# Experts of a mixture layer in split fp32r products in place of fp32 ones

## The edit

In both expert stages gate and up are computed as three fp32r products (high x high, high x low, low x high) in place of an fp32 product. ScalarE copies each landed weight part to an fp32r tile (the high part), VectorE subtracts it from the weights (the low part); the turned rows are parted the same way. The first stage has one pair of hi/lo weight tiles (`SPLIT` 1), the second has two. In the second stage (`SPLIT_DOWN`) the down weights and the turned product are parted as well. A slot of the ring is loaded again when its parts are made, not when its product is done (the down part of the first stage excepted). ScalarE now normalises the rows (the table holds -mean x rstd in place of the mean), and in the second stage scales the result. The first stage clears its semaphores by hand and ends with one more barrier. Left out below are the declarations of semaphores and one line of the mixer that follows from the table's new column.

```diff
@@ -105,8 +105,8 @@
 
-    def keep_stats(self, dve, E, mv, rstd):
-        dve.tensor_copy(self.table[:, :, E], mv[:, :, 0])
+    def keep_stats(self, dve, E, shift, rstd):
+        dve.tensor_copy(self.table[:, :, E], shift[:, :])
         dve.tensor_copy(self.table[:, :, E + 1], rstd[:, :])
...
@@ -184,13 +184,13 @@
                 far.close()
-                experts(nc, x_rows, tab1, x1, ring, T, E, D, KD, IN, KI, ident, slot_token, "a")
+                experts(nc, x_rows, tab1, x1, ring, T, E, D, KD, IN, KI, ident, slot_token, "a", 1, False)
             mixer(nc, x1, x2, out_rows, tab2, counts2, group, count_rows, NG, KD, MC, R, PAST, E, D, L, T, mixer_w,
                   w_out, conv_w, conv_b, b_dt, ident, marks, minus_half, gate_sb)
         with WeightRing(nc, moe_w, KD * IN, KI * D, "b") as ring:
             with nc.sbuf_tensor("cnt2", [P, 2, E, P], BF16, side="right") as cnt2:
                 find_slots(nc, T, E, marks, cnt2, counts2, slot_token, ring, "b")
-            experts(nc, x2, tab2, out_rows, ring, T, E, D, KD, IN, KI, ident, slot_token, "b")
+            experts(nc, x2, tab2, out_rows, ring, T, E, D, KD, IN, KI, ident, slot_token, "b", 2, True, last=True)
...
@@ -406,7 +405,7 @@
             def body(s, i, b):
                 def normal(j):
                     act.activation(XN[b][:, j, :], X[b][:, j, :], ACT.Identity,
-                                   bias=shift[b][:, j:j + 1], scale=kept[b][:, j, 1:2])\
+                                   bias=kept[b][:, j, 0:1], scale=kept[b][:, j, 1:2])\
                        .then_inc(xn_made, 1)
 
                 def copy_xt(j):
...
@@ -492,7 +491,7 @@
                         .then_inc(rstd_made, 1)
                     pool.wait_ge(var_made, s * 2 + 2)
                     pool.wait_ge(rstd_made, s + 1)
-                    pool.tensor_tensor(shift[b][:, :], neg_mean[b][:, :], kept[b][:, :, 1], ALU.mult)\
+                    pool.tensor_tensor(kept[b][:, :, 0], neg_mean[b][:, :], kept[b][:, :, 1], ALU.mult)\
                         .then_inc(shift_made, 1)
                 if not early(s):
                     pool.wait_ge(table_made, s - 1)
...
@@ -778,10 +781,14 @@
         zero = sb("zero", [P, 1], F32)
         mark = sb("mark", [P, 2 * RING], F32)
         XN = [sb(f"xn{k}", [P, D], F32) for k in range(2)]
-        XT = [sb(f"xt{k}", [P, KD, P], F32) for k in range(2)]
+        xt_hi = sb("xt_hi", [P, KD, P], F32R)
+        xt_lo = sb("xt_lo", [P, KD, P], F32R)
+        W_hi, W_lo = ([sb(f"w_{name}{k}", [P, 2 * GU + SPLIT_DOWN * KI * D], F32R) for k in range(SPLIT)]
+                      for name in ("hi", "lo"))
         act_g = [sb(f"act_g{k}", [P, IN], F32) for k in range(2)]
         gu = [sb(f"gu{k}", [P, IN], F32) for k in range(2)]
-        guT = [sb(f"guT{k}", [P, KI, P], F32) for k in range(2)]
+        guT = sb("guT", [P, KI, P], F32R if SPLIT_DOWN else F32)
+        guT_lo = sb("guT_lo", [P, KI, P], F32R) if SPLIT_DOWN else None
         result = [sb(f"result{k}", [P, D], F32) for k in range(2)]
         x_ps = psum("x", D)
         gate_ps = psum("gate", IN)
...
@@ -820,6 +831,13 @@
 
             return known(e) and e >= E
 
+        def columns(part):
+            at, n = ring.parts[part]
+            return slice(at, at + n)
+
+        def flat(t):
+            return t[:, :, :].rearrange("p k c -> p (k c)")
+
         @block.sync
         def _(sp):
             def body(i, k, e):
...
@@ -827,7 +845,7 @@
 
                 if known(i) and i == 0:
                     return
-                for part, done in enumerate((gate_done, up_done, down_done)):
+                for part, done in enumerate(w_made if SPLIT_DOWN else (*w_made, down_done)):
                     sp.wait_ge(done, e - RING + 1)
                     ring.load(sp, e, k, part)
             each(sp, body)
...
@@ -875,12 +893,18 @@
 
         @block.vector
         def _(dve):
-            def norm(i, e, k):
-                dve.wait_ge(rows_in[k], i * 16 + 16)
-                wait(dve, x_turned, e - 1)
-                dve.wait_ge(tab_in[k], i * 16 + 16)
-                dve.tensor_scalar(XN[k % 2][:, :], XG[k][:, :], tab[k][:, E:E + 1],
-                                  tab[k][:, E + 1:E + 2], ALU.subtract, ALU.mult).then_inc(xn_made, 1)
+            def low_w(e, k, part):
+                at = columns(part)
+                dve.wait_ge(w_hi_made[part], e + 1)
+                dve.tensor_tensor(W_lo[k % SPLIT][:, at], W[k % RING][:, at], W_hi[k % SPLIT][:, at],
+                                  ALU.subtract)\
+                   .then_inc(w_made[part], 1)
+
+            def low_xt(e):
+                dve.wait_ge(xt_hi_made, e + 1)
+                dve.tensor_tensor(xt_lo[:, :, :].rearrange("p k c -> p (k c)"), x_ps[:, :],
+                                  xt_hi[:, :, :].rearrange("p k c -> p (k c)"), ALU.subtract)\
+                   .then_inc(xt_made, 1)
 
             def mul(e, k):
                 dve.wait_ge(act_made, e + 1)
...
@@ -888,44 +912,104 @@
                 dve.tensor_tensor(gu[k % 2][:, :], act_g[k % 2][:, :], up_ps[:, :], ALU.mult)\
                    .then_inc(gu_made, 1)
 
-            norm(0, 0, 0)
-            norm(0, 1, 1)
-            mul(0, 0)
-
-            def body(i, k, e):
-                if not beyond(e + 2):
-                    norm(i + (k + 2) // RING, e + 2, (k + 2) % RING)
-                if not beyond(e + 1):
-                    mul(e + 1, k + 1)
+            def low_gu(e):
+                dve.wait_ge(guT_made, e + 1)
+                wait(dve, down_done, e)
+                dve.tensor_tensor(flat(guT_lo), gu_ps[:, :], flat(guT), ALU.subtract).then_inc(guT_lo_made, 1)
+
+            def give(e, k):
                 dve.wait_ge(down_done, e + 1)
                 wait(dve, added, (e - 1) * 16)
                 dve.tensor_scalar(result[k % 2][:, :], down_ps[k % 2][:, :],
                                   tab[k][:, bass.ds(e, 1)], None, ALU.mult).then_inc(result_made, 1)
+
+            low_w(0, 0, 0)
+            low_w(0, 0, 1)
+            low_xt(0)
+            mul(0, 0)
+            low_w(1, 1, 0)
+            low_xt(1)
+            low_w(1, 1, 1)
+            if SPLIT_DOWN:
+                low_w(0, 0, 2)
+
+            def body(i, k, e):
+                if SPLIT_DOWN:
+                    low_gu(e)
+                if not beyond(e + 2):
+                    low_w(e + 2, k + 2, 0)
+                    low_xt(e + 2)
+                if not beyond(e + 1):
+                    mul(e + 1, k + 1)
+                if not beyond(e + 2):
+                    low_w(e + 2, k + 2, 1)
+                if SPLIT_DOWN and not beyond(e + 1):
+                    low_w(e + 1, k + 1, 2)
+                if not SPLIT_DOWN:
+                    give(e, k)
             each(dve, body)
 
         @block.scalar
         def _(act):
-            def copy_xt(e, k):
+            def norm(i, e, k):
+                act.wait_ge(rows_in[k % RING], i * 16 + 16)
+                act.wait_ge(tab_in[k % RING], i * 16 + 16)
+                wait(act, x_turned, e - 1)
+                tab_k = tab[k % RING]
+                act.activation(XN[k % 2][:, :], XG[k % RING][:, :], ACT.Identity, bias=tab_k[:, E:E + 1],
+                               scale=tab_k[:, E + 1:E + 2]).then_inc(xn_made, 1)
+
+            def high_w(i, e, k, part):
+                at = columns(part)
+                act.wait_ge(ring.landed[part][k % RING], i * 16 + 16)
+                wait(act, (gate_done, up_done, down_done)[part], e - SPLIT + 1)
+                act.activation(W_hi[k % SPLIT][:, at], W[k % RING][:, at], ACT.Copy)\
+                   .then_inc(w_hi_made[part], 1)
+
+            def high_xt(e):
                 act.wait_ge(x_turned, e + 1)
-                act.activation(XT[k % 2][:, :, :].rearrange("p k c -> p (k c)"), x_ps[:, :], ACT.Copy)\
-                   .then_inc(xt_made, 1)
+                act.activation(xt_hi[:, :, :].rearrange("p k c -> p (k c)"), x_ps[:, :], ACT.Copy)\
+                   .then_inc(xt_hi_made, 1)
 
             def silu(e, k):
                 act.wait_ge(gate_done, e + 1)
                 act.activation(act_g[k % 2][:, :], gate_ps[:, :], ACT.Silu).then_inc(act_made, 1)
 
-            copy_xt(0, 0)
+            def give(e, k):
+                act.wait_ge(down_done, e + 1)
+                wait(act, added, (e - 1) * 16)
+                act.activation(result[k % 2][:, :], down_ps[k % 2][:, :], ACT.Copy,
+                               scale=tab[k][:, bass.ds(e, 1)]).then_inc(result_made, 1)
+
+            high_w(0, 0, 0, 0)
+            high_w(0, 0, 0, 1)
+            norm(0, 0, 0)
+            high_xt(0)
+            norm(0, 1, 1)
             silu(0, 0)
-            copy_xt(1, 1)
+            high_w(0, 1, 1, 0)
+            high_xt(1)
+            high_w(0, 1, 1, 1)
+            if SPLIT_DOWN:
+                high_w(0, 0, 0, 2)
 
             def body(i, k, e):
+                later = (i + (k + 2) // RING, e + 2, k + 2)
```

(79 more changed lines are left out.)

## The computation

```python
x = x + 0.5 * ffn(layernorm(x))      # first expert stage
x = x + mixer(layernorm(x))          # in projection, short convolution, gates, out projection
x = x + 0.5 * ffn(layernorm(x))      # second expert stage

def ffn(h):                          # 64 experts, top 8 of 64, at most 128 tokens for each expert
    probs = softmax(h @ gate_w.T)
    topk_p, topk_i = top_k(probs, 8); topk_p /= sum(topk_p)
    dispatch[e, pos] = h             # the first 128 tokens that chose expert e
    g = silu(dispatch @ w_gate.T)    # 512 -> 384
    u = dispatch @ w_up.T            # 512 -> 384
    y = (g * u) @ w_down.T           # 384 -> 512
    return sum over a token's experts of y * topk_p
```

## Baseline

| what | value |
|---|---|
| time, median of 3 runs | 2897.04 us (2892.52 to 2897.64) |
| profiled execution, its own time | 2893.76 us |
| its span | 2892.2 us |
| TensorE (PE) busy | 2646.9 us, 92% |
| VectorE (DVE) busy | 1455.9 us, 50% |
| ScalarE (ACT) busy | 1162.9 us, 40% |
| GpSimd (POOL) busy | 839.7 us, 29% |
| bytes by DMA | 478.47 MB, mean 165 GB/s |
| GB/s in the last three of 40 equal slices of the span | 326, 337, 172 |
| DMA share from 2860 to 2870 us | 0.22 |

### One profiled run, no edit

The page is one execution under the profiler, slowest core; times in us unless marked ns, Lnnn a source line. Parts: engine busy times, 40 slices in busy tenths (PEclk is TensorE's granted clock), DMA queues, the critical chain, the costliest instruction groups (busy, mean ns, idle before and its releaser), DMA issues. The chain is left out here.

```text
span 2892.2 us, 35921 instructions
## 1 busy us (share of the span) xinstructions
PE 2646.9 (92%) x11266; PEld 1867.4 (65%) x11266; DVE 1455.9 (50%) x3275; ACT 1162.9 (40%) x1987; POOL 839.7 (29%) x1204
## 2 busy tenths in 40 slices
PE   8958999999968999999999999999998499999997
PEld 7945555555546777777777777777776355555554
DVE  6834222222236677876777867768876312222221
ACT  5631111111135666665665756656654011111111
POOL 2103444454412121111221121221121144454453
PEclk9857999999989999999999999999999599999999
DMA  7847999999920111110111100111100589999996
GB/s 236 264 125 275 331 330 332 321 337 336 309 59 15 44 48 46 48 47 2 47 47 46 47 33 16 47 48 46 48 34 4 205 272 335 335 336 333 326 337 172
DMA packets 145653, 478.47 MB, mean 165 GB/s; under 512 B 32648, under 2 KB 32904, under 8 KB 145176
## 3 DMA queue, kind: packets, MB, share of 16 engines
q1 hardware_dynamic: 102556, 368.16, 35.7%
q0 software_dynamic: 43008, 109.34, 14.6%
HBM read 401.65 MB, written 92.57 MB: 171 GB/s over the span
## 5 line engine op out<-in xcount | busy, mean ns | idle before, releaser
L1534 PE MATMUL c_chunk<-c_xt_hi,w_in_hi 128*128 128x512 f32 x1024 | 415.9, 406 | 6.4 <-ACT c_temp L1431 4.6
L1535 PE MATMUL c_chunk<-c_xt_lo,w_in_hi 128*128 128x512 f32 x1024 | 408.3, 399 | 0.0
L1536 PE MATMUL c_chunk<-c_xt_hi,w_in_lo 128*128 128x512 f32 x1024 | 407.9, 398 | 0.0
L1522 POOL TENSOR_TENSOR c_gated<-c_gated,c_silu_z 128x512 f32<-128x512 f32 x128 | 166.6, 1302 | 550.7 <-ACT c_silu_z L1446 550.3
L1222 DVE SCALAR_TENSOR_TENSOR c_temp<-c_xs,c_taps,c_temp 128x512 f32<-128x512 f32 x384 | 287.3, 748 | 41.3 <-ACT c_temp L1431 30.4
L1534 PEld LDWEIGHTS c_chunk<-c_xt_hi,w_in_hi 128*128 128x128 f32 x1024 | 195.1, 191 | 54.1 <-ACT c_temp L1431 7.0
L1536 PEld LDWEIGHTS c_chunk<-c_xt_hi,w_in_lo 128*128 128x128 f32 x1024 | 194.6, 190 | 48.0
L1535 PEld LDWEIGHTS c_chunk<-c_xt_lo,w_in_hi 128*128 128x128 f32 x1024 | 195.2, 191 | 44.3
L62 POOL TENSOR_TENSOR c_rstd<-c_mv,minus_half 128x4 f32<-128x4 f32 x32 | 40.2, 1257 | 616.4 <-DVE c_neg_mean L1281 592.4
L1576 PE MATMUL c_out<-c_w_out_hi,c_half_hi 128*128 128x512 f32 x512 | 206.9, 404 | 13.0 <-ACT c_half_hi L1367 13.0
L1577 PE MATMUL c_out<-c_w_out_lo,c_half_hi 128*128 128x512 f32 x512 | 201.9, 394 | 0.0
(11 more groups left out here) (209 smaller groups left out, 5165.1 us busy)
## 6 DMA issues: line engine op xcount, KB each, us to landing
ma_w<-moe_w SPq DMA_DIRECT2D x192, 768.0 KB, 7.3
mb_w<-moe_w SPq DMA_DIRECT2D x192, 768.0 KB, 7.2
r_x<-x SPq DMA_DIRECT2D x16, 1024.0 KB, 5.4
x<-x SPq DMA_DIRECT2D x16, 1024.0 KB, 6.5
c_x<-x SPq DMA_DIRECT2D x16, 1024.0 KB, 5.5
x<-c_x POOLq DMA_DIRECT2D x16, 1024.0 KB, 4.8
out<-c_x POOLq DMA_DIRECT2D x16, 1024.0 KB, 6.9
w_stage<-w_in SPq DMA_DIRECT2D x16, 256.0 KB, 5.5
```

The lines of the kernel that those rows point to most:

```text
L1522: pool.tensor_tensor(gated[:, m, :], gated[:, m, :], silu_z[m % 2][:, :], ALU.mult)\
L1534: pe.matmul(bank, a[0], b[0], start=start, stop=False)
L1535: pe.matmul(bank, a[0], b[1], start=False, stop=False)
L1536: return pe.matmul(bank, a[1], b[0], start=False, stop=stop)
```

## Measured

Run time went up by 7.7%.

The changed kernel took 3115.7 us (median of 4 runs, 3103.1 to 3133.9) against 2895.7 us before: ratio 1.077, 95% interval 1.073 to 1.081. 2845 us had been forecast, in a range of 2795 to 2895.

What follows compares the result with a forecast made beforehand. It took both expert stages to be bound at once by the scatter-add chain, TensorE and DMA. From 2897 us it took 30 for faster loops and 24 for stage ends, added 2 for first weights and barrier: 2845 us, range 2795 to 2895.

Steps and rivals of the forecast that it cites:

- each engine's own work stays below the loop of 8.77 us: Expert stages, per expert: TensorE about 7.3 and 6.6 us, ScalarE 5.3 and 7.5, VectorE 5.4 and 6.9, all below 8.77.
- GpSimd's steps keep their length: Expert stages: about 0.8 us of mark and issue per scatter-add, carried over; no lengthening of GpSimd's work was counted.
- the scatter-add's 8 us is mostly congestion: Expert stages: a scatter-add's 8 us is mostly congestion, since one without weight traffic takes 4.89 us.
- its chain stays as it is: Expert stages: scatter-adds still follow one another, 7.30 to 8.4 us each plus about 0.8; weights alone may flow slightly faster.
- the forecast's own 4.89 us without weight traffic: Scatter-add: the time of one without weight traffic, 4.89 us, read from the earlier profile.
- TensorE's relief mostly doesn't come back: Expert loops: most of TensorE's 1.3 to 2.0 us saved is not regained, because DMA bytes and the scatter chain stay.
- The forecast's 30 us of a faster loop: Both expert stages: a loop of 8.5 us in place of 8.77, 0.25 x 120 = 30 us saved.
- each stage's end gains 12 us: Each stage's end: four experts behind the last weights ran at TensorE's pace, DMA nearly idle; about 12 us saved a stage.
- The way in which it would end slower: Expert loops: long vector passes, the first stage's single hi/lo buffer and semaphores give 9.1 us, about 2937 us; chance 0.13.

## Looking back

### Why the prediction was wrong

The main cause: each expert loop is closed by a circle of waits through GpSimd (result, scatter-add, gather of later rows, normalisation, parting, next result), and the change lengthened three links of it. The loop went from 8.74 to 11.02 us in the first stage and from 8.68 to 9.86 in the second. The three links are the long copies and subtractions that stand in front of the result, GpSimd's own instructions, which VectorE's subtractions hold up, and the landing of the scatter-add. With the rows gathered five experts ahead in place of three, the low parts formed from a PSUM operand and the second stage's weight loads spread, the changed kernel took 2896.4 us in place of 3115.7, the time of the kernel before (ratio 0.998). In that run the low parts hold other values, so it prices the loss and is no kernel to use.

**That each engine's own work stays below the loop of 8.77 us: right, and the wrong test.** ScalarE had been put at 5.3 and 7.5 us an expert, VectorE at 5.4 and 6.9. Busy shares over 300 us times the loop give 4.8 and 6.7 for ScalarE and 5.0 and 6.7 for VectorE. A copy of 1536 columns took 1.49 us and a subtraction 1.76, against 1.5 and 1.7. From this it was concluded that they cost nothing. This is the step that failed: work that fits beside a loop is not free when it lies in front of something on the loop's chain. The scaling of the result stood behind the copies and subtractions that wait for gathered rows, and the next gather stood behind that result. With the rows gathered five experts ahead in place of three, in the first stage alone, the kernel took 3033.9 us, 82 less.

**That GpSimd's steps keep their length: wrong.** The scatter-add's 0.8 us of marks and issue had been carried over from the trace before, and GpSimd's other instructions had not been counted. VectorE's new subtractions with two operands in SBUF hold GpSimd up: a one-column copy took 2.12 us where it ran into one, 0.78 elsewhere, and the gather of table rows 1.68 us on average in the second stage against 0.95. With one operand taken from PSUM, in three pieces (the low parts then hold other values), the kernel took 2984.4 us, 131 less; three pieces with both operands in SBUF gave 3049.6, so about half comes from the length of one instruction (in the first stage 63 of 98 us). The Trainium skill, SBUF — State Buffer, section "SBUF: two separate sides", says that a VectorE instruction with two SBUF inputs and a GpSimd instruction that reads SBUF exclude each other for a whole instruction. Both runs agree: with pieces of a third of the length the gather of table rows took 1.07 us in the first stage in place of 1.36, with one operand from PSUM 0.95.

**That the scatter-add's 8 us is mostly congestion, and that its chain stays as it is: wrong.** By the forecast's own 4.89 us without weight traffic, 3.1 of 8 us are congestion, less than half; that the weight loads cause this part is right. The range had no case in which the second stage's chain of scatter-adds gets slower by itself. Its landing rose from 7.8 to 8.9 us although the DMA engines were less busy (0.87 in place of 1.00), because the slots of the weight ring are now freed just when the scatter-add starts. Started 0.4 us before the last of three loads it landed in 9.25 us, started 2.35 us behind it in 7.77, and 6.31 us behind it, ahead of the next three, in 5.17. With early gathers and the PSUM operand the kernel took 2941.7 us, and with the loads spread as well 2896.4.

**That TensorE's relief mostly doesn't come back: right.** The products did get cheaper (an fp32r instruction of 384 columns every 0.17 us; 0.16 had been estimated), but TensorE had been one of three limits within 2%. With all three losses cured the DMA share was 1.00 at 318 GB/s in the second stage and the time that of before. The forecast's 30 us of a faster loop did not show: 8.78 and 8.86 us a loop in that run, against 8.74 and 8.68 before. (Without the spread loads the first stage, whose code is the same, took 8.56.)

**That each stage's end gains 12 us: wrong.** From the landing of the last weight part to that of the last scatter-add passed 31.1 and 30.8 us before, 32.6 and 39.8 in the changed kernel, 35.1 and 34.4 with all three cures. The experts there did follow one another faster, every 5.5 us with the cures in place of 7.3, but since a slot is freed earlier six of them were left behind the last weights in place of four.

**The way in which it would end slower** had been named: long passes, the single hi/lo buffer and their semaphores, 9.1 us a loop, 2937 us. The direction was that, and its chance of 0.13 too small, but the sum took 0.33 us a loop where 2.3 and 1.2 were measured, and the mechanism was neither the single buffer nor semaphores: the first stage came to 8.56 us a loop with both left in. The long passes had their part, but by their place in the circle and by what they did to GpSimd, not by filling an engine. Nothing in it was worked out from the order in which one engine's queue holds results back. The evidence lay in the trace before: in 300 us VectorE's normalisation already waited 107.6 us for the gather of table rows, and TensorE had a slack of about 0.1 us a loop. The waits of the kernel before, 400 to 700 us:

```profile
DVE ma_xn L882 <- DMA ma_tab<-tab,ma_fetched: 107.6, 34, 7.5
```

### What to carry to other kernels

When a loop has a chain through a slow queue (here GpSimd: scatter-add, then gather), write down the whole circle with its order on every engine before adding work, and ask of each new pass what stands behind it; busy shares below the loop time say nothing about it. Fetch far enough ahead that the circle has slack; putting what feeds that queue (the result) ahead of work for later iterations may do as well, but no run here tried it. If a cure of one link gives nothing, or makes it slower, try it on top of the others before dropping it: the spread loads alone cost 33 us, on top of the other two they gained 45 (0.9% and 1.8% of the time of the kernel before, by the ratios).

### What the hardware showed that was not expected

- A VectorE subtraction of 1536 columns with both operands in SBUF delays GpSimd. The timeline of the changed kernel, first stage, has a copy while no subtraction ran, one that fell upon one, and the subtraction, which ended within 0.03 us of it:

```profile
434.41 0.78 POOL L880 COPY ma_stored<-slot_token 128x1 int32 x1
```

```profile
447.75 2.12 POOL L880 COPY ma_stored<-slot_token 128x1 int32 x1
```

```profile
448.08 1.76 DVE L899 TENSOR_TENSOR ma_w_lo<-ma_w,ma_w_hi 128x1536 fp32r<-128x1536 f32 x1 [2.33 <-ACT ma_w_hi L966]
```

- The landing of an indirect scatter-add of 128 rows varied from 5.2 to 9.3 us with its place against three weight loads of 768 KB, and not with the mean DMA share (5.2 us at a share of 0.92, 7.8 at 1.00, 9.3 at 0.87). The Trainium skill, DMA: Bandwidth & Descriptors, section "SWDGE vs HWDGE vs iDMA", says that software and hardware queues are served in turn inside a DMA engine. The turns seen here were not row by row: in the changed kernel's second stage the first row of the scatter-add moved 5.0 us after its start, and in the last 3.8 of them some 260 records of the weight loads began; it then landed within 0.2 us of one of the loads (medians). With the low parts from PSUM, where it starts ahead of the loads, its first row moved after 2.2 us. Whether its transfers stood ready earlier, the records do not tell.
- TensorE's granted clock fell to 0.88 of full speed on average in the first stage, where its turns waited up to 7.5 us for rows; six fp32 instructions of the down product took 4.24 us after such a wait and 2.74 elsewhere. With the gathers early and the low parts from PSUM the granted clock was 0.99. The results did not wait for the down product there, so this is a sign of the circle and not shown to be a cause of the loss.
